# The causal mask of the attention scores: from bf16 matmuls on TensorE to an addition within VectorE's row maximum

**Trace summary.** How to read it: one execution, slowest core, us unless ns; L and a number is a source line. 1 busy time by engine, 2 the same in 40 slices (tenths; PEclk the granted TensorE clock), 3 DMA queues, 4 the chain that set the end, 5 groups by cost and what they waited for, 6 DMA issues and landing times. The chain is left out here.

```text
span 1449.5 us, 20939 instructions
## 1 busy us (share of the span) xinstructions
PE 1331.6 (92%) x7824; PEld 1025.6 (71%) x7824; DVE 785.4 (54%) x1441; ACT 631.4 (44%) x1115; POOL 489.4 (34%) x450
## 2 busy tenths in 40 slices
PE   7999699999979989999999967999996899999998
PEld 5688466666658867788887845666664787878786
DVE  8755477767535547543434346776762574334422
ACT  3433245545523346454444412544543564444443
POOL 0123533333022315444434463131200244444344
PEclk9999899999989979999999988999998799999999
DMA  7000454244000026322222222111100452223223
GB/s 180 1 0 1 84 82 67 46 67 65 4 1 0 1 79 196 103 73 81 66 74 74 87 65 55 33 34 35 39 19 23 147 157 68 83 66 92 67 83 107
DMA packets 57590, 94.40 MB, mean 65 GB/s; under 512 B 13617, under 2 KB 18353, under 8 KB 57425
## 3 DMA queue, kind: packets, MB, share of 16 engines
q1 hardware_dynamic: 50928, 83.70, 21.3%
q0 software_dynamic: 5120, 8.92, 3.9%
q10 hardware_dynamic: 1440, 0.44, 0.1%
HBM read 70.14 MB, written 2.36 MB: 50 GB/s over the span
## 5 line engine op out<-in xcount | busy, mean ns | idle before, releaser
L751 POOL TENSOR_TENSOR HLM<-HFM,HHM 128x512 fp32r<-128x512 f32 x176 | 238.8, 1359 | 267.8 <-ACT HHM L717 266.8
L214 PE MATMUL PS<-W,HHM 128*128 128x512 f32 (+1 forms) x800 | 297.1, 406 | 15.6 <-POOL HLM L751 15.6
L840 DVE TENSOR_TENSOR HFM<-HR,GB 128x512 f32<-128x512 f32 x176 | 133.5, 761 | 319.2 <-ACT HR L704 164.1
L1245 ACT ACTIVATE PT<-PS 128x512 f32<-128x512 f32 (+1 forms) x352 | 177.6, 557 | 182.8 <-PE PS L1453 141.0
L205 PE MATMUL PS<-XH,W 128*128 128x512 f32 (+1 forms) x472 | 196.1, 415 | 38.3 <-DVE W L1257 20.3
L215 PE MATMUL PS<-W,HLM 128*128 128x256 f32 (+1 forms) x800 | 225.9, 282 | 0.0
L1311 DVE TENSOR_REDUCE NM<-PS 128x2 f32<-128x1024 f32 (+3 forms) x224 | 196.3, 911 | 49.8 <-PE PS L1420 48.7
L704 ACT ACTIVATE HR<-PS,B 128x512 f32<-128x512 f32 (+1 forms) x200 | 137.3, 686 | 141.6 <-PE PS L207 140.1
L214 PEld LDWEIGHTS PS<-W,HHM 128*128 128x128 f32 (+1 forms) x800 | 151.8, 190 | 61.9 <-POOL HLM L751 25.5
L206 PE MATMUL PS<-XH,W 128*128 128x512 f32 (+1 forms) x472 | 191.8, 406 | 0.0
L207 PE MATMUL PS<-XL,W 128*128 128x512 f32 (+1 forms) x472 | 191.3, 405 | 0.0
(11 more groups left out here) (141 smaller groups left out, 2145.3 us busy)
## 6 DMA issues: line engine op xcount, KB each, us to landing
GB<-gates SPq DMA_DIRECT2D x64, 256.0 KB, 3.2
WRAW<-in_m_w SPq DMA_DIRECT2D x50, 256.0 KB, 3.2
QZ<-QKH SPq DMA_DIRECT2D x128, 64.0 KB, 2.6
GB<-gates SPq DMA_DIRECT2D x32, 224.0 KB, 3.0
GB<-gates SPq DMA_DIRECT2D x32, 192.0 KB, 2.8
KS<-QKH POOLq DMA_DIRECT2D x80, 64.0 KB, 3.7
GB<-gates SPq DMA_DIRECT2D x32, 160.0 KB, 2.7
QZ<-QKL SPq DMA_DIRECT2D x64, 64.0 KB, 3.7
```

Source lines behind the costliest of these rows:

```text
L214: pe.matmul(PS[:, 4 + j, :].rearrange("p (a n) -> p a n", a=2), h_hi[:, tok], w, start=first, stop=False)
L751: pool.tensor_tensor(HL[0:w, k % 2, :], h_tile(k), HH[0:w, k % 2, :].bitcast(F32), ALU.subtract).then_inc(ms["hl"], 1)
L840: dve.tensor_tensor(HF[:, k % 2, :], HR[:, k % HRN, :], GB[:, n % NG, :], ALU.mult).then_inc(ms["h"], 1)
L1245: act.activation(PT[:, m % RING, 0:w], PS[:, st_bank(m), 0:w], ACT.Exp, scale=0.25).then_inc(A["exp"], 1)
```

**Starting point.**

- median of 3 runs: 1450.97 us (1449.37 to 1453.01)
- the profiled execution: 1451.34 us, span 1449.5 us
- TensorE matmul busy: 1331.6 us (92%)
- TensorE weight load busy: 1025.6 us (71%)
- VectorE busy: 785.4 us (54%)
- ScalarE busy: 631.4 us (44%)
- GpSimd busy: 489.4 us (34%)
- row maxima, line 1311, VectorE: 224 instructions, 196.3 us, mean 911 ns
- score matmuls, line 1417: 512 instructions, 139.7 us, mean 366 ns
- mask matmuls, line 1420: 512 instructions, 75.1 us, mean 229 ns

**Computes.**

```python
qkv = x @ Wqkv.T + b_qkv
scores = einsum('bqhd,bkhd->bhqk', q, k) * scale + bias[None, :, None, :]
scores = where(causal[None, None, :, :], scores, -1e9)
p = softmax(scores, axis=-1)
ctx = einsum('bhqk,bkhd->bqhd', p, v).reshape(B, S, D)
return ctx @ Wout.T + b_out
```

**Patch.** The two mask matmuls that follow each pair of score matmuls go. VectorE's reduction, one instruction for two or four heads and a query tile, becomes one instruction per head and query tile, which adds the mask to the scores, writes the negated sum back over them in PSUM, and gives the minimum of what it writes as the negated row maximum. The mask tile is widened with zeros to 512 columns, so that its last n columns fit a query tile of n keys. Per quad that is 16 instructions in place of 7. The number of maxima that the waits count is changed to match. The scratch of the DMA queues written by software is set to 8192 bytes.

```diff
@@ constants
     c["c_maskT"] = c["c_mask"].T.copy()
+    c["c_mask"] = np.concatenate([np.zeros((P, SEQ - P), np.float32), c["c_mask"]], 1)
@@ attn_phase
-                MKB = ab("MKB", [P, P], BF16)
+                MKB = ab("MKB", [P, SEQ], BF16)
...
-                READS = (1, 2, 1, 2, 1)
+                READS = (2, 4, 2, 4, 4)
@@ VectorE, event S
-                            b0, c0 = 2 * (i % 2), 4 * y
+                            b0 = 2 * (i % 2)
                             if kind == "C":
-                                parts = [(1, slice(c0, c0 + 4), PS[:, b0:b0 + 2, :].rearrange("p h (z n) -> p h z n", z=2))]
+                                parts = ((0, 1, 0), (1, 1, 2 * P))
+                            elif kind == "A":
+                                parts = ((pair, 3, 0),)
                             else:
-                                cols = slice(c0 + 2 * pair, c0 + 2 * pair + 2)
-                                spans = ((3, 0, SEQ),) if kind == "A" else ((0, 0, P), (2, P, SEQ))
-                                parts = [(qt, cols, PS[:, b0:b0 + 2, lo:hi]) for qt, lo, hi in spans]
-                            for qt, cols, src in parts:
-                                dst = NM[:, qt, cols]
-                                if kind == "C":
-                                    dst = dst.rearrange("p (z h) -> p h z", h=2)
-                                dve.tensor_reduce(dst, src, AX.X, ALU.max, negate=True).then_inc(A["smax"], 1)
+                                parts = ((pair, 0, 0), (pair, 2, P))
+                            for pr, qt, c0 in parts:
+                                n = (qt + 1) * P
+                                for h in range(2):
+                                    z, src = 4 * y + 2 * pr + h, PS[:, b0 + h, c0:c0 + n]
+                                    dve.tensor_tensor_reduce(out=src, in0=src, in1=MKB[:, SEQ - n:], scale=-1.0,
+                                                             scalar=-2.0 * PAD, op0=ALU.add, op1=ALU.min,
+                                                             accum_out=NM[:, qt, z:z + 1]).then_inc(A["smax"], 1)
@@ TensorE, event S
                                     z = 4 * y + 2 * pr + h
-                                    pe.matmul(PS[:, b0 + h, c0:c0 + n], QZ[0:MAXROW, z, qt * P:(qt + 1) * P],
-                                              KS[0:MAXROW, kidx(a, z), 0:n], start=True, stop=False)
-                                for h in range(2):
-                                    mm = pe.matmul(PS[:, b0 + h, c0 + n - P:c0 + n], IDB[:], MKB[:], start=False, stop=True)
+                                    mm = pe.matmul(PS[:, b0 + h, c0:c0 + n], QZ[0:MAXROW, z, qt * P:(qt + 1) * P],
+                                                   KS[0:MAXROW, kidx(a, z), 0:n], start=True, stop=True)
                             mm.then_inc(A["s"], 1)
@@ kernel
-    nc = bacc.Bacc("TRN2", target_bir_lowering=False, num_devices=1)
+    nc = bacc.Bacc("TRN2", target_bir_lowering=False, num_devices=1, dynamic_dma_scratch_size=8192)
```

**Effect.** Run time went down by 1.2%.

The changed kernel takes 1434.64 us (median of 4 runs, 1432.17 to 1437.15), against 1451.99 us before (4 runs, 1449.37 to 1454.65): a ratio of 0.9881, 95% interval 0.9852 to 0.991. It is faster by 17 us, where a slower kernel, 1458 us, was forecast. The profiled execution took 1436.57 us, with a span of 1434.8 us.

A forecast was written before the change was run, and what follows sets the result against it. TensorE was taken to set the pace of the attention stages; its 26 us gain from the dropped mask matmuls would be eaten by stalls on VectorE, with some 8 us more, giving 1458 us, range 1428 to 1490 us.

The forecast's parts named there:

- what bounds the kernel: In the two attention stages TensorE sets the pace, busy for 213.71 of 230 us and 203.22 of 212 us.
- the sign of each part: Attention stages: taking 512 mask matmuls from TensorE gains time; VectorE's added work holds up the scores and loses time.
- the quarter that the prediction named: VectorE's free share of each attention stage, about a quarter; it was busy for 156.02 and 152.72 us.
- the gain on TensorE: Attention stages: 256 mask pairs at 0.10 us each give 26 us, nearly all on the path; closer score matmuls might double that.
- the price of the maximum: Getting the row maximum out of each of 512 VectorE instructions: between nothing and 77 us (0.15 us each).
- nine more fixed parts per quad of heads: VectorE's 16 instructions instead of 7 cost 1.35 us more per quad, 43 us over 32 quads.
- the middle: Between a free row maximum and one costing 77 us on VectorE; there both engines want about 195 us.
- The prediction's lower bound: Row maximum at no cost: VectorE then needs 178 us of the first attention stage and 174 us of the second.
- both engines wanting the same time: Attention stages: TensorE and VectorE both want about 195 us, and the score banks allow TensorE only two units of lead.
- its strongest way to the other side: Maximum nearly free, VectorE below TensorE, most of 26 us arrives, about 1430 us; chance of over 0.3% faster: 0.35.
- The stalls: Attention stages: bursts of other VectorE work hold up the next scores and matmuls behind, eating the 26 us and some 8 more.

**Why the prediction was wrong.**

**The main cause.** The kernel is faster because TensorE sets the pace of the attention stages and no longer issues the 512 mask matmuls. With these alone taken out, and VectorE's reductions as they were, the kernel took 1431.58 us against 1452.89 us, 21 us less. With VectorE's new work and the mask matmuls kept, it took 1455.61 us, about 3 us more than before. The two make up the measured 17 us within the scatter of the runs. The smaller DMA scratch and the wider mask tile alone brought no gain (ratio to the kernel before 1.001, 0.9993 to 1.0027).

**Right: what bounds the kernel, and the sign of each part.** TensorE bounds the stages, the mask matmuls lie on its path, and VectorE's dearer work pushes back through the two pairs of score banks. TensorE's waits for the maxima rose from 3.5 to 11.2 us; with the mask matmuls gone and the reductions as before they were already 7.0 us. VectorE had 32% and 28% of its time free in the two attention stages, a little more than the quarter that the prediction named.

**Nearly right: the gain on TensorE.** 0.10 us per mask pair and 256 pairs made 26 us, "nearly all on the path". With the mask matmuls taken out and VectorE's reductions as they were, the first scores gave up 27.6 us from start to start, but 21 us arrived. In the trace 7 us came back around the second computation of the scores (keys on the partitions): about half where TensorE waits for VectorE's maxima behind it (7.0 instead of 3.5 us), and the rest within it, where the weight loads waited 37.7 instead of 22.4 us for ScalarE's exponentials. A gain on the longest engine ends where the next engine's results are not there yet.

**Wrong: the price of the maximum, the step that turned the sign.** The prediction had VectorE pay 43 us for nine more fixed parts per quad of heads, and then between nothing and 77 us for getting the maximum out of each instruction, and went by the middle, about 81 us in all. VectorE's instructions of the row maximum were busy for 43.9 us more (196.3 to 240.2). The fixed part had been read from durations, which overlap between instructions that follow each other; on a busy engine the price is the distance of the starts.

By that, a reduction costs 1.04 ns a column and 0.07 us, not 0.15, and the new instruction 1.04 ns a column and 0.12 us, the read of the maximum included. Nine more parts of 0.07 us are then 19 us over 32 quads, and 0.05 us more for each of the 512 new instructions 25 us: 44 us, where the prediction's middle had 43 and 38. Bringing the maximum out is an instruction of its own of 142 ns, but in 453 of 512 cases the next one starts at the same moment. That the prediction's lower bound, 43 us, equals the measured sum is luck: it joins a fixed part twice too large with a maximum that costs nothing. At 44 us VectorE stays below TensorE in the two attention stages, 379.8 against 442.4 us of busy time, so the case from which the forecast took its stalls, both engines wanting the same time, does not arise. The prediction named a maximum at almost no extra cost as its strongest way to the other side, 1430 us, and gave it too little weight.

**The stalls, about right for the price assumed.** Kernels that differ in VectorE's work (the first also in the scale of the exponential and the DMA scratch), all without mask matmuls on the first scores, give the curve:

| VectorE busy us | of it maxima and added work | kernel us | us per us of that work over the last step |
|---|---|---|---|
| 783.8 (old reductions) | 194.8 | 1431.58 | |
| 821.2 (the change) | 240.2 | 1434.64 | 0.07 |
| 839.3 (two small writes more per tile) | 258.2 | 1442.03 | 0.41 |
| 870.0 (one small addition more per tile) | 287.3 | 1459.10 | 0.59 |
| 900.4 (two small additions more per tile) | 325.0 | 1478.08 | 0.50 |

The first 45 us of VectorE are nearly free (3 us, within the scatter of the runs), the next cost about half of themselves. At the price that the prediction assumed, 81 us over the kernel before, the line between the third and fourth rows gives 1453 us by the second column and 1457 us by the first, beside the forecast 1458 us. So the coupling was judged well and fed with a price nearly twice too high. One reservation: some 32 of the 48.8 us that the small additions put on top of the changed kernel came as waits of 0.8 to 3.3 us beside GpSimd, and blocks may stall more than an even price would. The even dose, the two small writes, shows the bend by itself: 18 us cost 7.4.

The prediction had no term for TensorE's clock. From row to row of the table TensorE stood longer at the lower of its two clock levels within the attention stages: 44.7, 60.3, 70.3, 78.3 and 99.1 us. Its matmuls of 256 columns start 0.21 us apart there and 0.12 us at the higher level; by an estimate from that and from the time for which TensorE was busy there (30.0, 40.6, 47.9, 57.3 and 69.9 us), at most 3 to 5 us of each step are paid there. No run held the clock still, so this share is not shown apart from the waits.

**What to carry to other kernels.**

Price a short operation on an in-order engine by the distance from its start to the next one's start, not by its duration. Work moved from the longest engine to one with slack is nearly free while the slack lasts (0.07 us per us here) and then bends quickly (0.4 to 0.6), so the price of the moved operation decides the sign, and an unpriced term deserves a wide range with weight at its low end too. Before counting a gain on the longest engine in full, look which other engines its next instructions wait for.

**What the runs showed of the hardware beyond that.**

- A VectorE addition of one column with two inputs in SBUF, 153 ns in the median, took up to 3316 ns beside a running GpSimd instruction (30 of 512 over 0.3 us). The Trainium skill, page "SBUF — State Buffer", section "SBUF: two separate sides", states that a VectorE operation with two SBUF inputs and a GpSimd operation that reads SBUF exclude each other for a whole instruction; the trace agrees, with 1.18 us for one column beside GpSimd's 1.27 us. The mask-and-maximum instruction, with one input in PSUM and one in SBUF, never showed it in 512 instances (longest 740 ns), nor did the one-column writes without inputs (59 ns, all 1024).
- Adding a small operation behind each of VectorE's accumulator reads cost less than its duration: two writes of 59 ns moved the distance of 512-column tiles from 0.65 to about 0.69 us.
